# Loading TensorE's matmul destinations six at a time instead of 24 at a time, in the build of a graph kernel's adjacency matrix

## What was changed

TensorE's one load of 24 places at the start of each batch goes. Each of the batch's four groups loads its own six places instead, ahead of its waits; the first group's load stands ahead of the waits for the batch's one-hot tables, as the load of 24 did. Matmuls, one-hots, copies and additions, and the semaphores with their values, stay.

```diff
--- before.py
+++ after.py
@@ -582,16 +582,17 @@
                 nc.tensor.matmul(flat[:, b * 512:(b + 1) * 512], zero[:, 0:P], zero[:, :], start=True, stop=True)
 
             def batch(n, slot):
-                _, offsets = nc.values_load_multi_w_load_instructions(
-                    keep["offset"][0:1, bass.ds(n * BUILD_BATCH, BUILD_BATCH)], engines=[mybir.EngineType.PE],
-                    min_val=0, max_val=2 * REGION_COLS - BUILD_COLS,
-                    skip_runtime_bounds_check_because="the chip counted these places itself")
-                pe.wait_ge(cols_hot, n + 1)
-                pe.sem_inc(tick, 1)
-                pe.wait_ge(rows_hot, n + 1)
-                pe.sem_inc(tick, 1)
                 for g in range(BATCH_GROUPS):
 
+                    _, offsets = nc.values_load_multi_w_load_instructions(
+                        keep["offset"][0:1, bass.ds(n * BUILD_BATCH + g * BUILD_GROUP, BUILD_GROUP)],
+                        engines=[mybir.EngineType.PE], min_val=0, max_val=2 * REGION_COLS - BUILD_COLS,
+                        skip_runtime_bounds_check_because="the chip counted these places itself")
+                    if g == 0:
+                        pe.wait_ge(cols_hot, n + 1)
+                        pe.sem_inc(tick, 1)
+                        pe.wait_ge(rows_hot, n + 1)
+                        pe.sem_inc(tick, 1)
                     pe.wait_ge(added, n * BATCH_GROUPS + g + 1)
                     pe.sem_inc(tick, 1)
                     pe.wait_ge(copied, n * BATCH_GROUPS + g + 1)
@@ -602,7 +603,7 @@
                         nc.tensor.matmul(part[:, g % 2, b * 512:b * 512 + BUILD_W], zero[:, 0:P], zero[:, 0:BUILD_W],
                                          start=True, stop=True)
                     for k in range(g * BUILD_GROUP, (g + 1) * BUILD_GROUP):
-                        last = nc.tensor.matmul(flat[:, bass.ds(offsets[k], BUILD_COLS)], row_hot[:, slot, k // 2, :, k % 2],
+                        last = nc.tensor.matmul(flat[:, bass.ds(offsets[k - g * BUILD_GROUP], BUILD_COLS)], row_hot[:, slot, k // 2, :, k % 2],
                                                 col_hot[:, slot, k // 2, :, k % 2], start=False, stop=True,
                                                 skip_group_check=True)
                     last.then_inc(summed, 1)
```

## The computation

```python
def _gcn_layer(x, W, b, src, dst, norm, num_nodes):
    h = x @ W
    msg = h[src] * norm[:, None]
    agg = jax.ops.segment_sum(msg, dst, num_segments=num_nodes)
    return agg + b
...
edge_index = jnp.stack([src, dst])
x = _layernorm(x + _L0_gnn_ref(x, edge_index, ...))   # two GCN layers with relu
x = _layernorm(x + _L1_gnn_ref(x, ...))               # relation vectors, GRU cell
x = _layernorm(x + _L2_gnn_ref(x, edge_index, ...))   # edge attention
x = _layernorm(x + _L3_gnn_ref(x, edge_index, ...))   # one GCN layer
return x
```

## The kernel as it stood

| | |
|---|---|
| median of 3 executions | 2539.49 us (2535.82 to 2541.7) |
| profiled execution | 2546.21 us, span 2544.6 us |
| build loop, first to last start of its matmuls (L605) | 233.3 to 489.9 us |
| TensorE matmuls busy, whole span | 1984.1 us (78%) |
| ScalarE's copy of a group (L573), x136, mean | 1170 ns |
| VectorE's addition of a group (L525), x136, mean | 361 ns |
| VectorE's comparisons of a batch (L506), x34 each, mean | columns 2658 ns, rows 1751 ns |
| VectorE, ScalarE, GpSimd busy, whole span | 1499.3, 1051.6, 556.3 us |

### One profiled run, no edit

The page is one execution under the profiler, slowest core; times in us unless marked ns, Lnnn a source line. Parts: engine busy times, 40 slices in busy tenths (PEclk is TensorE's granted clock), DMA queues, the critical chain, the costliest instruction groups (busy, mean ns, idle before and its releaser), DMA issues. The chain is left out here.

```text
span 2544.6 us, 46607 instructions
## 1 busy us (share of the span) xinstructions
PE 1984.1 (78%) x8945; PEld 1153.5 (45%) x8946; DVE 1499.3 (59%) x4455; ACT 1051.6 (41%) x2565; POOL 556.3 (22%) x631
## 2 busy tenths in 40 slices
PE   3786666599579749979585699988999988855985
PEld 1233444455445425545352355545555555533553
DVE  5897777620330360027584688888888888855006
ACT  0894666510010010013111487787777777722000
POOL 0000000000000000000010465566656556610001
PEclk8897667699899879989887798899999999977997
DMA  2000000055520330023231365566666566665714
GB/s 68 0 0 4 0 0 0 24 162 166 183 65 26 106 120 27 21 95 105 74 112 51 114 180 171 171 185 182 176 179 182 171 180 183 179 214 173 243 40 153
DMA packets 227754, 285.34 MB, mean 112 GB/s; under 512 B 23840, under 2 KB 192104, under 8 KB 227705
## 3 DMA queue, kind: packets, MB, share of 16 engines
q1 hardware_dynamic: 186441, 146.65, 19.0%
q0 software_dynamic: 41280, 138.31, 18.0%
HBM read 224.75 MB, written 60.12 MB: 112 GB/s over the span
## 5 line engine op out<-in xcount | busy, mean ns | idle before, releaser
L1437 POOL DMA_INDIRECT edge_kv<-kv,edge_src_now x440 | 464.1, 1055 | 201.7 <-issue 105.3
L1458 PE MATMUL edge_ps_d<-edge_w,edge_attr 65*128 65x512 f32 x880 | 445.5, 630 | 74.4 <-DMA edge_attr<-attr_t 72.3
L759 PE MATMUL agg_sums<-first_adj,agg_parts 128*128 x2400 | 418.0, 337 | 66.9 <-DVE agg_parts L713 66.9
L759 PEld LDWEIGHTS agg_sums<-first_adj,agg_parts 128*128 128x128 f16 x2400 | 235.3, 99 | 250.9 <-issue 85.8
L1566 DVE SCALAR_TENSOR_TENSOR edge_prod<-edge_ps_q,all_q_scale,edge_kv 128x256 f32<-128x256 f32 x440 | 202.9, 480 | 101.3 <-DMA edge_kv<-kv,edge_src_now 97.9
L1458 PEld LDWEIGHTS edge_ps_d<-edge_w,edge_attr 65*128 65x128 f32 x880 | 158.1, 198 | 224.5 <-issue 221.2
L1509 ACT ACTIVATE edge_d_kv<-edge_ps_d 128x512 f32<-128x512 f32 x440 | 232.3, 601 | 32.4 <-PE edge_ps_d L1458 32.0
L1484 PE MATMUL edge_ps_m<-edge_message,edge_hot 128*128 128x256 f32 x880 | 218.4, 393 | 5.5 <-DVE edge_message L1579 5.5
L1484 PEld LDWEIGHTS edge_ps_m<-edge_message,edge_hot 128*128 128x128 f32 x880 | 175.0, 199 | 81.8 <-issue 61.9
L573 ACT ACTIVATE first_adj<-build_part 128x1200 f32 x136 | 159.1, 1170 | 116.3 <-PE build_part L605 104.9
L1589 DVE TENSOR_TENSOR edge_total<-edge_total,edge_ps_m 128x256 f32 x440 | 181.8, 413 | 24.7 <-PE edge_ps_m L1484 24.2
(11 more groups left out here) (259 smaller groups left out, 2342.2 us busy)
## 6 DMA issues: line engine op xcount, KB each, us to landing
adj_copy<-first_adj SPq DMA_DIRECT2D x8, 2500.0 KB
second_adj<-adj_copy SPq DMA_DIRECT2D x6, 2500.0 KB
edge_attr<-attr_t SPq DMA_DIRECT2D x440, 32.5 KB
edge_dst_all<-dst_place SPq DMA_DIRECT2D x110, 128.0 KB
agg_t<-agg_staged SPq DMA_DIRECT2D x64, 200.0 KB
agg_raw<-x SPq DMA_DIRECT2D x75, 128.0 KB, 2.1
gcn_agg<-agg_t SPq DMA_DIRECT2D x75, 128.0 KB, 2.7
edge_kv<-kv,edge_src_now POOLq DMA_INDIRECT x440, 4.3
```

The lines of the kernel that those rows point to most:

```text
L759: last = nc.tensor.matmul(ps[:, par, h, 0:CHUNK], parts[:, s, part, h * P:(h + 1) * P], adj[:, s, bass.ds((j * 2 + par) * CHUNK, CHUNK)], ...
L1437: nc.gpsimd.indirect_dma_start(kv[:, k, :], None, io["kv"], bass.IndirectOffsetOnAxis(ap=src_now[:, k:k + 1], axis=0), bounds_check=NODES_ ...
L1458: nc.tensor.matmul(ps_d[:, k % G, :], attr[:, k, :], w[:, :], start=True, stop=True).then_inc(multiplied, 1)
```

## Measured

Slower: a run takes 3.5% more time than it did.

| | before | after |
|---|---|---|
| median | 2537.65 us (2534.76 to 2541.7, 4 executions) | 2627.65 us (2624.8 to 2631.2, 4 executions) |
| build, start of the first group to start of the last | 233.0 to 488.8 us | 230.5 to 577.3 us |
| one batch (mean) | 7.58 us | 10.28 us |

The changed kernel takes 1.0354 times as long (95% interval 1.0332 to 1.0376), 90 us more. The build's loop grew from 255.8 to 346.8 us, by 91 us, 2.70 us a batch (34 batches), and that accounts for the whole rise. In the two traced executions the span grew by 78.6 us only (2544.6 to 2623.1): everything outside the loop was 12.4 us shorter in the one after. Outside the loop the six kernels' traces differ by up to 22 us (2275.6 to 2297.7), although nothing was changed there, so the loop's own time is the surer measure.

A forecast was written before the change was run, and what follows sets the result against it. TensorE's sequencer was taken to bound the build: 3 x 1.75 + 2.15 + 0.2 = 7.6 us a batch, plus 0.1, so 7.7 against 7.53, times 34 about 6 us more: 2545 us, range 2529 to 2570.

The forecast's parts named there:

- The direction: Whole kernel: slower, chance 0.47, against faster 0.26 and within 0.2% 0.27; about 6 us more.
- the load of a group's six places: TensorE's sequencer in the build: about 65 ns a place and 60 ns fixed, about 0.45 us; four are 1.8 us a batch.
- the time between a load and the next: Build, each group: 0.84 us from first matmul to load, some 0.45 for own waits; with the load, groups 1.75 us apart.
- the batch's longer wait: Build, the group with the batch's waits: 0.84 + 0.45 + 0.85 = 2.15 us.
- the loop's jump: Build loop, every second batch: 0.2 us a batch on average.
- one address operation more in each group: Build, each group: a further address operation, 60 ns; with a group held by VectorE's comparison it adds 0.1 us.
- the sequencer would be the limit: Build: TensorE's sequencer limits, groups 1.75 us apart; ScalarE (1.17 us a group) and VectorE (5.9 us a batch) keep up.
- TensorE's waits for ScalarE and VectorE would vanish: Build: with groups 1.75 us apart, ScalarE and VectorE keep up; waits that held groups 1.65 and 1.37 us apart go.
- the wait for VectorE's comparison: Build: a group held by VectorE's 2.66 us comparison; with the further address operations it adds 0.1 us.
- The prediction's rival: Build: sequencer ahead of matmuls, a group 1.20 + 0.45 = 1.65 us, batch 7.25, kernel about 2530; faster had chance 0.26.

## Afterwards

### Why the prediction was wrong

The prediction said 2545 us, 7.7 us a batch in place of 7.53, in a range of 2529 to 2570 us; 2627.65 us were measured against 2537.65 before. The direction was right, held at a chance of 0.47, and the size was off by a factor of about fifteen (90 us against a forecast rise of some 6). The terms of its sum were the load of a group's six places, the time between a load and the next, the batch's longer wait and the loop's jump. One of them failed.

**The failed term: 0.45 us for a load of six places.** It was drawn as a straight line through two sizes, VectorE's load of four (0.344 us) and TensorE's of 24 (1.617 us), about 65 ns a place. (The line through the two gives 64 ns a place and 0.47 us for six, nearly the same.) Both are multiples of four and both begin at a multiple of four of their table; six are not, and every second load of six begins two places past one. They took 0.817 us from an aligned start and 1.472 us from the other, 4.58 us a batch in place of the forecast 1.8. The 2.78 us of difference, times 34, is about 94 us: with it the forecast becomes 10.48 us a batch and 2639 us, against 10.28 and 2628 measured. A small slip stands beside it: the one address operation more in each group was priced at 60 ns, so 0.24 us a batch, but entered with another wait at 0.1 in all. Measured were 119 of them at 51 ns over the build, where 17 at 60 ns stood before, so 0.15 us a batch more.

**The main cause of the 90 us is therefore the longer register loads themselves, whose time goes by the address and the count of the words they read.** Their sum over the build rose by 100.6 us (55.2 to 155.8), and the build's loop by 91.0 (255.8 to 346.8). When each group loaded eight aligned places in place of its six, so more data, each load fell to 0.592 us and the loop by 75.0 us. When the kernel before, with its one load of 24, had its table moved by eight bytes, the load went from 1.617 to 5.669 us and the kernel to 2693 us. When the table was moved in the changed kernel, the long loads changed places with the short ones.

The median durations of TensorE's loads fit one rule within about 2%, 0.07 us fixed, 0.26 us for each run of four places that begins a multiple of four (16 bytes) from the start of the unshifted table, and 0.235 us for each place left over, with every place counted as left over when the load begins off such a start (aligned, below, means such a start):

| load on TensorE | measured us | by the rule |
|---|---|---|
| 4 places, aligned (another stage, L1446) | 0.332 | 0.33 |
| 8, aligned | 0.592 | 0.59 |
| 12, aligned | 0.849 | 0.85 |
| 24, aligned | 1.617 | 1.63 |
| 6, aligned | 0.817 | 0.80 |
| 6, eight bytes off | 1.472 | 1.48 |
| 24, eight bytes off | 5.669 | 5.71 |

In every kernel the first load of the build took about 0.2 us longer. The rule is fitted to these seven; that address and count set the time is shown, how the sequencer reads the places is not. Offsets other than eight bytes were not tried. The Trainium skill, on its page "Runtime: NRT & Kernel Launch", section "Instruction fetch mechanics", puts a register load at about 200 ns a register even in bulk; the loads that the page means are from HBM. The loads here, from SBUF, come near that only off the aligned start (5.669 / 24 = 0.236 us a place); from it, 24 places took 0.067 us each.

**What held.** The prediction said that with a load ahead of every group the sequencer would be the limit. Beside the load it had 1.30 us a group, and 1.90 at a batch's start; after the change it is 1.27 to 1.29 and 1.87 on average (periods of 2.08 us with a load of 0.82, 2.74 to 2.76 with one of 1.47, and 2.69 with 0.82 at the batch's start). It said that TensorE's waits for ScalarE and VectorE would vanish, and this held as well. Before the change the third and fourth group of nearly every batch started 0.14 to 0.15 us behind the copy that they needed; after it those copies had ended at least 2.1 us and VectorE's additions at least 1.8 us before, and groups two to four started 0.41 to 0.44 us behind the end of their own load. So the wait for VectorE's comparison that was added to the sum did not come, a term of less than 0.1 us a batch. With these terms as measured and loads of 0.59 us, 8.0 us a batch were forecast for the kernel whose groups load eight aligned places, and 8.05 were measured.

**The way to the other side.** The prediction's rival was that the sequencer would run ahead of the matmuls, that a group would so cost only 1.20 us and its load, and that the split would gain, at about 2530 us. With four loads it did not: 1.27 us and more stood beside each. But with two loads of twelve aligned places the split did gain: 0.9966 times the kernel before (0.9944 to 0.9988), a batch of 7.21 us in place of 7.58. The loads' sum was then 57.9 us beside 55.2, so what splitting in two does is seen apart from what the loads cost: the loop was 12.6 us shorter, and no group started right behind a copy of ScalarE's that it needed, as two in each batch had before. Four pieces are another matter. Even with eight aligned places each, where the loads' sum was 80.6 us, the loop was 16.0 us longer than before. Of the 91 us, then, 75 are the difference between loads of six and loads of eight aligned places, and 16 come with four loads a batch at all.

**The clock is not the cause.** The granted clock in the build was 0.50 (1.2 GHz) after the change and 0.67 on average before. The build with two loads of twelve ran at 0.50 too and was the fastest of all; its groups without a load followed at 1.20 us, where the second groups of a batch before followed the first at 1.09 to 1.21.

### What to carry to other kernels

Where TensorE loads registers from SBUF, as here, cut the load only at multiples of four 4-byte words, begin it a multiple of four words from the start of a table that is not itself laid off by eight bytes, and round its count up to four even if the surplus is not used: eight aligned words took 0.592 us where six took 0.817 or 1.472. A cost per element read off two sizes holds for sizes of their kind: in the kernel before every register load, on any engine, had 4, 8 or 24 words, and VectorE's of 4 and 8 (0.344 and 0.597 us) give 63 ns a word, just as the line did. So before a size or an address of another kind is priced, look whether both points share a divisor that the new one lacks. And the idle time that a profile puts down to another engine's semaphore may be the engine's own register load: after the change 114.2 us of it were put down to ScalarE's copies, which had ended two microseconds earlier. Compare the end of the load with the end of the work that is named.

### What was unexpected of the hardware

Eight bytes in the address of a table cost 148 us (2693.11, one execution, against 2544.81), 137 of them in the loop: the same load of 24 registers took 1.617 or 5.669 us.

The granted clock of TensorE was lower where its idle time was spread. With one period of 3.3 to 3.8 us between group starts in each batch the mean clock of the build was 0.67, and matmuls of 200 columns took 335 ns on average by the page before; with a load ahead of every group, or of every second one, it was 0.50 (1.2 GHz) over the whole stretch, and they took 361 ns after the change. With one period of 7.4 to 7.9 us, in the kernel before with its table moved, it was 0.62. The rows of the matmuls after and before, and that kernel's window:

```profile
L606 PE MATMUL build_part<-build_col_hot,build_row_hot 128*128 128x200 f16 x816 | 157.8, 361 | 0.0
...
L605 PE MATMUL build_part<-build_col_hot,build_row_hot 128*128 128x200 f16 x816 | 144.6, 335 | 0.0
...
234.00:626.00 392.00, 171.64 (x1346) 126.75 (x1347) 185.55 (x199) 155.94 (x134) 0.00 (x0) 0.62 0.00 0
```

In the build with two loads of twelve TensorE was busy 176.57 of 241 us, a larger share than before (169.93 of 256), and still had the lower clock. No run here settles what sets the clock.
